# Offset convolution in plain float32 on four column tiles, and a gather table of half the size

## What was changed

The offset convolution takes the normalised image and the weights in plain float32, without a split into high and low parts. Its weights are padded from 27 to 32 columns; four chunks are computed together, each in its own 32 columns of the array, in two groups. The transposes of the image are put between the taps of the first group. The table keeps two pixels a row (a pixel and the one below it), so each pixel is written twice instead of four times; a gather still reads 4 KB, which are two neighbouring rows, so that rows of successive indices overlap. The weights for the stage and for the deformable convolution are loaded during the covariance stage. The zeros at the table's border go in 7 transfers instead of 16. In the deform stage only the order of the corners changes.

```diff
                     sp.dma_start(t, d).then_inc(loaded, 16)
+                load_ahead(sp, ahead, ahead_loaded)
+                sp.wait_ge(ahead_loaded, 16 * len(ahead))
...
-def offsets_and_table(nc, gm, ident, ow_dram, ob_dram, base_dram, table_dram, X, IDX, CW, gn, ahead):
+OMW = 32
+TOGETHER = P // OMW
+
...
+        GROUPS = NCH // TOGETHER
...
-        xh = n.sb("x_high", [P, CB, PAD3 * PAD3], F32R)
-        xl = n.sb("x_low", [P, CB, PAD3 * PAD3], F32R)
-        owh = n.sb("offset_w_high", [P, CB, TAPS * OM], F32R)
-        owl = n.sb("offset_w_low", [P, CB, TAPS * OM], F32R)
...
+        xf = n.sb("x_framed", [P, CB, PAD3 * PAD3])
...
-        om = n.sb("om", [OM, 2, CH])
+        om = n.sb("om", [P, GROUPS, CH])
         omt = n.sb("om_t", [P, TILES, OM])
-        zero = n.sb("zero", [P, C])
-        xt = n.sb("x_turned", [P, 2, ROWS // 2, C])
+        zero = n.sb("zero", [P, 2 * C])
+        xt = n.sb("x_turned", [P, NCH, ROWS // 2, C])
...
-        corner = table_dram.rearrange("(y x) (q c) -> q y x c", x=TAB, c=C)
+        pair = table_dram[0:TAB * TAB, :].rearrange("(y x) (d c) -> d y x c", x=TAB, c=C)
...
-                with sp.Fori(0, NCH // 2) as i:
-                    for u in range(2):
-                        sp.wait_ge(xt_ready, i * 4 + 2 * (u + 1))
-                        for q in range(4):
-                            dy, dx = divmod(q, 2)
-                            for r in range(2):
-                                lines = corner[q, ds(i * (2 * ROWS) + (u * ROWS + r + 1 - dy), ROWS // 2, 2), 1 - dx:1 - dx + SIDE, :]
-                                sp.dma_start(lines.rearrange("y x c -> x y c"),
-                                             xt[r * SIDE:(r + 1) * SIDE, u, :, :]).then_inc(kept[u], 16)
-                for u in range(2):
-                    sp.wait_ge(kept[u], 16 * 8 * NCH // 2)
-                sp.wait_ge(ahead_loaded, 16 * len(ahead))
+                for c in range(NCH):
+                    sp.wait_ge(xt_ready, 2 * (c + 1))
+                    for d in range(2):
+                        for r in range(2):
+                            y = c * ROWS + r + 1 - d
+                            lines = pair[d, y:y + ROWS - 1:2, 1:1 + SIDE, :]
+                            sp.dma_start(lines.rearrange("y x c -> x y c"),
+                                         xt[r * SIDE:(r + 1) * SIDE, c, :, :]).then_inc(kept, 16)
+                sp.wait_ge(kept, 16 * 4 * NCH)
...
-                pool.wait_ge(border, 4 * CB + 1)
-                done = 0
-                for q in range(4):
-                    dy, dx = divmod(q, 2)
-
-                    for line in ({0, TAB - 1} if not dy else {TAB - 2, TAB - 1}):
-                        pool.dma_start(corner[q, line, :, :], zero[0:TAB, :]).then_inc(zeroed, 16)
-                        done += 16
-                    rows = slice(1 - dy, 1 - dy + SIDE)
-                    for line in ({0, TAB - 1} if not dx else {TAB - 2, TAB - 1}):
-                        pool.dma_start(corner[q, rows, line, :], zero[0:SIDE, :]).then_inc(zeroed, 16)
-                        done += 16
-                pool.wait_ge(zeroed, done)
+                pool.wait_ge(border, 2 * CB + 1)
+                for x in (0, TAB - 1):
+                    pool.dma_start(table_dram[x:TAB * TAB:TAB, :], zero[0:TAB, :]).then_inc(zeroed, 16)
+                for d, lines in enumerate(((0, TAB - 1), (TAB - 2, TAB - 1))):
+                    for line in lines:
+                        pool.dma_start(pair[d, line, 1:1 + SIDE, :], zero[0:SIDE, 0:C]).then_inc(zeroed, 16)
+                pool.dma_start(table_dram[TAB * TAB:TAB * TAB + 1, :], zero[0:1, :]).then_inc(zeroed, 16)
+                pool.wait_ge(zeroed, 16 * 7)
...
-                for c in range(NCH):
+
+                def norm(c):
                     for b in range(CB):
                         at = slice(c * CH, (c + 1) * CH)
                         act.activation(xn[:, b, at], X[:, b, at], ACT.Identity, scale=gn.scale[:, b:b + 1],
                                        bias=gn.shift[:, b:b + 1]).then_inc(normed, 1)
-                        act.activation(inside(xh, b, c), padded(X[:, b, at], SIDE), ACT.Identity,
-                                       scale=gn.scale[:, b:b + 1], bias=gn.shift[:, b:b + 1]).then_inc(high, 1)
-                for t in range(2 * NCH):
+
+                norm(0)
+                for t in range(TURNS):
+                    c, j = divmod(t, 2)
+                    if j == 0 and c + 1 < NCH:
+                        norm(c + 1)
                     act.wait_ge(turned, t + 1)
-                    c, j = divmod(t, 2)
-                    if c >= 2:
-                        act.wait_ge(kept[c % 2], 16 * 8 * (c // 2))
-                    act.activation(xt[:, c % 2, 2 * j:2 * j + 2, :].rearrange("p t c -> p (t c)"), ps_t[:, t % 2, :],
+                    act.activation(xt[:, c, 2 * j:2 * j + 2, :].rearrange("p t c -> p (t c)"), ps_t[:, t % 2, :],
                                    ACT.Identity).then_inc(xt_ready, 1)
-                    if t in (NCH + 3, 2 * NCH - 1):
-                        h = 0 if t == NCH + 3 else 1
-                        act.wait_ge(omt_ready, h + 1)
-                        act.activation(mask[:, half(h), :], omt[:, half(h), 2 * TAPS:], ACT.Sigmoid).then_inc(masked, 1)
+                for h in range(GROUPS):
+                    act.wait_ge(omt_ready, h + 1)
+                    act.activation(mask[:, half(h), :], omt[:, half(h), 2 * TAPS:], ACT.Sigmoid).then_inc(masked, 1)
 
             @block.tensor
             def _(pe):
                 gn.tensor_join(pe, ps_gn[:, :], gm[:, :])
-                pe.wait_ge(w_split, 2)
-                pe.wait_ge(border, 4 * CB)
+                pe.wait_ge(border, 2 * CB)
 
                 def turn(t):
 
                     if t >= 2:
                         pe.wait_ge(xt_ready, t - 1)
+                    pe.wait_ge(normed, CB * (t // 2 + 1))
                     for j in range(2):
                         for b in range(CB):
                             mm = pe.transpose(ps_t[:, t % 2, (j * CB + b) * P:(j * CB + b + 1) * P],
                                               xn[:, b, (2 * t + j) * P:(2 * t + j + 1) * P], ident[:, :])
                     mm.then_inc(turned, 1)
 
-                def turn_om(c):
-                    pe.wait_ge(om_ready, c + 1)
-                    for t in range(4 * c, 4 * c + 4):
-                        h, i = divmod(t, HB)
-                        mm = pe.transpose(ps_m[:, h, i * OM:(i + 1) * OM], om[:, c % 2, (t - 4 * c) * P:(t - 4 * c + 1) * P],
-                                          ident[0:OM, 0:OM])
+                def turn_om(h):
+                    pe.wait_ge(om_ready, h + 1)
+                    for i in range(TC):
+                        mm = pe.transpose(ps_m[:, h, i * P:(i + 1) * P], om[:, h, i * P:(i + 1) * P], ident[:, :])
                     mm.then_inc(om_turned, 1)
 
-                for c in range(NCH):
-                    if c >= 2:
-                        pe.wait_ge(om_ready, c - 1)
-                    pe.wait_ge(low, CB * min(c + 2, NCH))
-                    for b in range(CB):
-                        for t in range(TAPS):
-                            for w, xs in ((owh, xh), (owh, xl), (owl, xh)):
-                                mm = pe.matmul(ps_o[0:OM, c % 2, :], w[:, b, t * OM:(t + 1) * OM],
-                                               padded(xs[:, b, :], PAD3)[:, c * ROWS + t // 3:c * ROWS + t // 3 + ROWS, t % 3:t % 3 + SIDE],
-                                               start=b == 0 and t == 0 and xs is xh and w is owh,
-                                               stop=b == CB - 1 and t == TAPS - 1 and w is owl)
-                    mm.then_inc(conv, 1)
-                    if c:
-                        turn_om(c - 1)
-                    for t in range(2 * c, 2 * c + 2):
-                        turn(t)
-                turn_om(NCH - 1)
+                turn(0)
+                turn(1)
+                for h in range(GROUPS):
+                    pe.wait_ge(framed, CB * min(TOGETHER * (h + 1) + 1, NCH))
+                    for k in range(CB * TAPS):
+                        b, t = divmod(k, TAPS)
+                        for j in range(TOGETHER):
+                            y = (h * TOGETHER + j) * ROWS + t // 3
+                            mm = pe.matmul(ps_o[j * OMW:(j + 1) * OMW, h, :], ow[:, b, t * OMW:(t + 1) * OMW],
+                                           padded(xf[:, b, :], PAD3)[:, y:y + ROWS, t % 3:t % 3 + SIDE],
+                                           start=k == 0, stop=k == CB * TAPS - 1)
+                        if k == CB * TAPS - 1:
+                            mm.then_inc(conv, 1)
+                        if h == 0 and k + 2 < TURNS:
+                            turn(k + 2)
+                        if h == 1 and k == 2:
+                            turn_om(0)
+                turn_om(1)
...
```

(153 more changed lines are left out.)

## What the kernel has to compute

```python
# layer 2: x = x + dcnv2(group_norm(x))
om = conv3x3(x, offset_w) + offset_b          # 256 -> 27 channels, SAME
offset, mask = om[..., :18], sigmoid(om[..., 18:])
pos = clip(base + tap + offset, 0, 65)        # 9 taps per pixel, y and x
y1, x1 = floor(pos_y), floor(pos_x)
v1, v2, v3, v4 = px[y1, x1], px[y1, x1+1], px[y1+1, x1], px[y1+1, x1+1]
value = (hh*hw*v1 + hh*lw*v2 + lh*hw*v3 + lh*lw*v4) * mask
out = einsum('nhwc,cf->nhwf', value, dcn_weight)   # c = 9 x 256
```

## Baseline

| what | value |
|---|---|
| median of 3 runs | 2870.98 us (2870.15 to 2873.2) |
| profiled execution, its own time | 2871.19 us |
| its span | 2869.4 us |
| PE busy | 2581.9 us (90%) |
| DVE busy | 2221.0 us (77%) |
| ACT busy | 1675.3 us (58%) |
| mean granted TensorE clock | 0.923 |
| DMA moved | 283.03 MB, mean 99 GB/s |
| software queue (the gathers, and the zeros at the border) | 42112 packets, 152.08 MB |

### One profiled run, no edit

One profiled execution on the slowest core, in us unless ns is written; L12 is line 12 of the kernel. 1 busy time (PEld: TensorE's weight loads), 2 busy tenths in 40 slices (PEclk: granted clock), 3 DMA queues, 4 the chain that ended last, 5 costly groups with the idle time before them and its releaser, 6 DMA issues. The chain is left out here.

```text
span 2869.4 us, 59110 instructions
## 1 busy us (share of the span) xinstructions
PE 2581.9 (90%) x23458; PEld 1472.7 (51%) x23458; DVE 2221.0 (77%) x2747; ACT 1675.3 (58%) x2599; POOL 290.4 (10%) x332
## 2 busy tenths in 40 slices
PE   6999999599999999999999777938988989878878
PEld 2444444255556665555666444424444554666565
DVE  7999999589888988888888623169999715775785
ACT  3011111499999999999999214035555331786662
POOL 0000000000000000000000001057777310000000
PEclk9999999699999999999999888958999999768857
DMA  5142321601010101011010203589999510000002
GB/s 181 58 144 97 118 86 44 179 5 44 7 41 7 43 5 44 9 39 44 4 44 7 76 11 92 149 312 409 408 395 403 231 78 1 6 2 2 1 2 118
DMA packets 98897, 283.03 MB, mean 99 GB/s; under 512 B 12204, under 2 KB 44460, under 8 KB 94484
## 3 DMA queue, kind: packets, MB, share of 16 engines
q0 software_dynamic: 42112, 152.08, 13.5%
q1 hardware_dynamic: 43036, 106.25, 12.3%
q10 hardware_dynamic: 13504, 21.11, 2.1%
HBM read 232.05 MB, written 47.34 MB: 97 GB/s over the span
## 5 line engine op out<-in xcount | busy, mean ns | idle before, releaser
L988 ACT ACTIVATE att_exp<-att_scores,att_affine_now 128x1368 f32<-128x1368 f32 x771 | 1035.0, 1402 | 11.8 <-PE att_scores L919 11.1
L919 PE MATMUL att_scores<-att_q_stack,att_k_stack 128*32 128x456 f16 x9276 | 822.1, 358 | 25.7 <-DMA att_k_stack<-unit_parts 17.0
L953 PE MATMUL att_pv<-att_exp,att_v_stack 128*32 128x456 f32 x4608 | 824.4, 547 | 1.1 <-issue 1.1
L1050 DVE TENSOR_TENSOR att_exp_sum<-att_exp_sum,att_exp 128x1368 f32<-128x1368 f32 x384 | 607.9, 1583 | 19.9 <-ACT att_exp L988 2.3
L919 PEld LDWEIGHTS att_scores<-att_q_stack,att_k_stack 128*32 128x32 f16 x9276 | 361.7, 96 | 364.5 <-ACT att_exp L988 212.5
L933 PE MATMUL att_pv<-att_exp_sum,att_pick 128*32 128x456 f32 x1158 | 538.8, 547 | 0.0
L402 PE MATMUL conv_pm<-conv_points,conv_w_points 128*128 128x504 f32 (+2 forms) x928 | 396.4, 587 | 0.7 <-ACT conv_stage L492 0.7
L1046 DVE TENSOR_TENSOR att_exp_sum<-att_exp 128x1368 f32<-128x1368 f32 x192 | 304.0, 1583 | 112.1 <-ACT att_exp L988 112.1
L1686 POOL DMA_INDIRECT dcn_gathered<-corner_table,corners_index x288 | 271.3, 942 | 233.1 <-SPq L1679 126.7
L953 PEld LDWEIGHTS att_pv<-att_exp,att_v_stack 128*32 128x32 f32 x4608 | 250.7, 110 | 85.2 <-issue 2.6
L402 PEld LDWEIGHTS conv_pm<-conv_points,conv_w_points 128*128 128x128 f32 x928 | 174.7, 190 | 222.4 <-issue 220.8
(11 more groups left out here) (255 smaller groups left out, 2840.6 us busy)
## 6 DMA issues: line engine op xcount, KB each, us to landing
corner_table<-off_x_turned SPq DMA_DIRECT2D x64, 256.0 KB, 3.9
conv_w_even<-in_w_v SPq DMA_DIRECT2D x12, 960.0 KB, 4.8
att_q_stack<-unit_parts SPq DMA_DIRECT2D x36, 256.0 KB, 6.0
att_k_stack<-unit_parts SPq DMA_DIRECT2D x36, 256.0 KB, 6.8
unit_parts<-conv_stage ACTq DMA_DIRECT2D x8, 1024.0 KB, 4.0
conv_w_odd<-in_w_v SPq DMA_DIRECT2D x12, 640.0 KB, 6.0
conv_w_even<-in_w_k SPq DMA_DIRECT2D x12, 384.0 KB, 3.0
att_v_stack<-v_turned SPq DMA_DIRECT2D x9, 512.0 KB, 10.4
```

The lines of the kernel that those rows point to most:

```text
L919: mm = pe.matmul(sc[k:k + HD, mt % 2, c, 0:QC], ks[:, s, mt * P + k:mt * P + k + HD], qs[:, s, BEGIN[nb] + c * QC:BEGIN[nb] + (c + 1) * QC ...
L953: mm = pe.matmul(pv[c * HD:(c + 1) * HD, slot, 0:QC], vs[s][:, mt, :], e[:, mt % R, c, :], start=mt == 0, stop=mt == MT - 1)
L988: act.activation(e[:, mt % R, :, :], sc[:, mt % 2, :, 0:QC], ACT.Exp, scale=rate, bias=cur[:, slot, 1:2]).then_inc(exped, 1)
L1050: dve.tensor_tensor(t, t, e[:, at + k, :, :], ALU.add).then_inc(added, 1)
```

## Forecast, written ahead of the run

TensorE was taken to bound the offsets stage: about 44 us instead of 115, then VectorE's 8 us tail, so the first gather comes 77 us earlier and later gathers keep pace; forecast 2794 us, range 2784 to 2812.

## Timing with the edit

The kernel now needs 2.7% less time.

The changed kernel took 2793.41 us, median of 4 runs (2792.44 to 2794.21), against 2871.72 us of the kernel before in the same comparison: a ratio of 0.9727 with a 95% interval of 0.9712 to 0.9743, 78 us less. The forecast was 2794 us.

What follows compares the result with a forecast made beforehand.

Steps and rivals of the forecast that it cites:

- the prediction's own move of the first gather: End of the offsets stage: the first gather after the table writes moves from 1886.9 to about 1809, put at 77 us earlier.
- That TensorE bounds the stage before: Offsets stage of the kernel before: the convolution's three kinds of product fill TensorE from 1758.3 to near 1873.
- Four float32 matmuls of 512 columns in 0.86 us: Offset convolution: four column tiles at once, two records per matmul, take 0.86 us a step; 36 steps take 31 us.
- Some 4 us for switching between transposes and tiled matmuls and for a low clock: Offset convolution on TensorE: some 4 us for switching and a low clock at the start, within about 44 us.
- That the convolution could start 2 us earlier in the stage: Start of the offset convolution: about 2 us earlier, at 1756, as neither weights nor low parts are waited for.
- That the tail on VectorE, not the table writes, sets the end: End of the offsets stage: VectorE's 8 us tail ends near 1808; 32 writes of 0.94 us need 30 us, ending before 1800.
- That the gathers keep their pace with overlapping rows: Gathers after the offsets stage: same bytes in 4 KB pieces, same pace; if reads split, 100 us lost, about 2895 us.
- What the halved table is worth: Table writes in the offsets stage: 32 issues needing 30 us, no longer setting the end; no separate gain named.
- What the early load is worth: Weight load moved to the covariance stage: lies beside work waiting on short chains, not transfers; no separate gain named.

## Review

### Why the prediction was right

The main cause is that four chunks of the offset convolution run on TensorE at once, each in its own 32 columns of the array (a column tile). The stage that holds it took 59.4 us instead of 137.5, which is 78.1 us, and the measured time fell by 78.3 us. With the same 144 float32 matmuls ordered so that one column tile follows another, the kernel took 2875.8 us (one run), no less than the 2871.3 us of before, though all other parts of the change were in it. Plain float32 is thus no gain by itself: three float32r products, started 0.24 us apart in the kernel before, take 0.72 us, and one plain product in one column tile 0.86 us. Whether the split products could also run in four column tiles was not tried, so it stays open whether the gain needs plain float32 at all.

TensorE took 43.6 us from the first to the last matmul of the convolution, where the forecast said 44. That the total came within 1 us of 2794 us is partly luck: the prediction's own move of the first gather, from 1886.9 to 1809, is 78 us and not the 77 it went on with, and four runs of the changed kernel spread over 1.8 us.

- **That TensorE bounds the stage before.** Right. With the old convolution kept and the rest of the change made, the kernel took 2867.5 us, 3.75 us less than before; in the kernel before transfers were 47 to 53% busy from 1757 to 1837, TensorE 97 to 100%.
- **Four float32 matmuls of 512 columns in 0.86 us, from the attention stage, which runs such tiles with 456 columns.** Right. In the second group of chunks the last 15 steps (a step is the four matmuls of one tap and channel block) ran in 13.09 us, 0.87 us each, at a granted clock of 1.00 (2.4 GHz). The Trainium skill, "TensorEngine Tiling (Array Packing)", section Tiling Modes, says that tiles operate independently and can multiply in parallel; the trace agrees, since one matmul and four transposes took 1.57 us with one tile after another, and four matmuls and four transposes 1.58 us in the changed kernel.
- **Some 4 us for switching between transposes and tiled matmuls and for a low clock.** Right in sum; the forecast did not say how much of it was which. Four matmuls and four transposes took 1.58 us, against 0.87 us for the matmuls and 0.55 us for four transposes that follow one another (8 in 1.09 us in the kernel before): some 0.17 us each time, 2.3 us over the 14 times in the first group. The same section of the Trainium skill says that a change of the tiling mode drains TensorE; the 0.17 us fit that, though no run here isolates a drain. The clock was granted at 0.50 (1.2 GHz) from 1751 to 1757, after TensorE had waited 5 us for the stage to begin, and 0.69 in the mean from 1757 to 1765. There the first four matmuls took 1.87 us up to the next transposes, the transposes 1.04 us and the second four matmuls 1.30 us, where 1.00, 0.59 and 1.00 us are usual later: 1.6 us more. Together that is 3.9 us. With 31.3 us for the 36 steps, 7.6 us for the 14 groups of image transposes between them and 0.7 us for the transposes of the first offsets, it makes 43.5 of the 43.6 us.
- **That the convolution could start 2 us earlier in the stage.** Right in the stage's own time: it started 7.1 us after the stage's start instead of 8.9. From the span's start it was 1758.3 us in both traces, because the stage began 1.8 us later. The six traces scatter there, from 1748.1 to 1751.3 us, and not by the early loads: without the early load of the deformable weights the covariance stage took 90.2 us from its first transfer to its end in each of two traces, with it 88.5 to 90.7 us in the other four. Of the two reasons given, that neither the weights nor the low parts are waited for, the first is worth nothing alone: with the old convolution kept and its weights loaded early it started 9.1 us into the stage, behind VectorE's low parts, which wait for ScalarE. In the changed kernel VectorE fills the convolution's input from the image itself.
- **That the tail on VectorE, not the table writes, sets the end.** Right, but with less room than forecast. The 32 writes were issued in 33.9 us, with one wait of 3 us for the second chunk in it, and not in 30 us; they were done near 1795, VectorE at 1809.6. The forecast took the writes as bound by an issue of 0.94 us. The first four, with no other table write under way, were issued in 3.3 us (0.83 us each), the 28 from 1763.9 on in 27.5 us (0.98 us each) beside transfer engines that were 94% busy at some 255 GB/s, which speaks for the transfers' rate as their limit and not for the issue. It changed the sum by nothing.
- **That the gathers keep their pace with overlapping rows.** Right: 397 GB/s over 370 us in the kernels before and after, and 981.8 us from the first gather to the end of the span instead of 982.5.
- **What the halved table is worth.** The prediction gave it no price of its own. Put back to full size beside the new convolution, it made the kernel 17.8 us slower than the variant measured in the same comparison with the weights loaded late (2811.6 against 2793.8 us): the 16.8 MB of writes lasted until 1828 and held up the first gather. Beside the old convolution, half the table and the early loads together were worth 3.75 us. So the new convolution with the table of full size gained 60 us of the 78 (2871.3 to 2811.6); the last 18 need both.
- **What the early load is worth.** Nothing that can be measured: with the 2304 KB of weights loaded at the start of the stage again the kernel took 2793.8 us against 2793.4. The transfer engines had room there, 32% busy in the first 6 us.

### What to carry to other kernels

When a matmul uses 32 columns or fewer, give neighbouring instructions different column tiles; here the same instructions ordered tile by tile gained nothing, so the order of the loops is the change. This was shown for plain float32 with 512 columns moving, in a stage that TensorE bounds. After a bound falls by two thirds, price the next one before it is dropped from the sum: the transfer engines were half idle before, and the table writes would have taken 18 of the 78 us had they stayed as they were. A transfer that is moved off a stage pays only where the transfer engines or its consumer wait for it; read their share in the first microseconds of the stage.

### What the hardware showed that was not expected

Matmuls ordered tile by tile still overlap at the border between two column tiles: in the run with that order 11 records ran in the 2.6 us about a change of tile, 7 in each of the other stretches, and four times two records started within some 0.03 us of each other, as if the first two matmuls of the new tile ran beside the last two of the old one (the rows do not name the tile, so that is a reading). Seven such changes gave back some 12 of the 124 us that 144 matmuls of 0.86 us would take.

The table writes, whose packets are mostly 1 KB (8.39 MB in 8704 packets), moved 242 to 269 GB/s at a share of 91 to 95% of the transfer engines, while the gathers of 4 KB rows moved 397 GB/s at a full share. How much of this is the size of the packet, and how much the direction of the transfer, was not tried.
